# Attention over edges: the links between steps transposed into PSUM with gaps and scanned there, and the last chain of the one-head pass moved behind the sums

**Profiler page.** The page is one execution under the profiler, slowest core; times in us unless marked ns, Lnnn a source line. Parts: engine busy times, 40 slices in busy tenths (PEclk is TensorE's granted clock), DMA queues, the critical chain, the costliest instruction groups (busy, mean ns, idle before and its releaser), DMA issues.

```text
span 3221.2 us, 53736 instructions
## 1 busy us (share of the span) xinstructions
PE 2412.0 (75%) x10312; PEld 1702.2 (53%) x10313; DVE 2190.8 (68%) x6567; ACT 1424.2 (44%) x2912; POOL 2159.4 (67%) x2261
## 2 busy tenths in 40 slices
PE   4799999836556564888888898888888737766775
PEld 3566666524434442566666676666666524444444
DVE  6666666536666667666666645777777638888888
ACT  4222222213333335566666454444444536555552
POOL 4677777457777774777777505777776267777782
PEclk9899999967787876899999999999999968777777
DMA  5555555534444443788888703444445044444451
GB/s 147 184 170 170 169 170 170 129 108 130 129 128 127 126 122 65 248 259 259 266 257 263 178 33 122 130 128 129 129 128 100 27 121 135 136 137 136 136 111 40
DMA packets 241357, 471.46 MB, mean 146 GB/s; under 512 B 51099, under 2 KB 151239, under 8 KB 241212
## 3 DMA queue, kind: packets, MB, share of 16 engines
q0 software_dynamic: 101248, 278.25, 32.6%
q1 hardware_dynamic: 139964, 191.78, 17.8%
HBM read 397.35 MB, written 72.48 MB: 146 GB/s over the span
## 4 chain that ended last, share of the span: by engine, by line
PE 51%; DVE 17%; issue 15%; POOL 6%; DMA 4%; ACT 4%; DVEq 3%; SPq 0%; ACTq 0%; POOLq 0%
PE psum L1217 14%; PE psum L1371 12%; PE psum L1249 10%; DVE acc L1740 5%; PE psum L1510 3%; POOL G L724 3%; PE psum L1238 2%; POOL HT L724 2%; DVE G L2221 2%; DVE G L2157 1%; POOL Q L724 1%; DVE onehot L2137 1%; DVEq L370 1%; DMA HT<-table_gat,srcI 1%; DVEq L1740 1%
## 5 line engine op out<-in xcount | busy, mean ns | idle before, releaser
L1740 DVE TENSOR_TENSOR acc<-acc,psum 128x256 f32 (+2 forms) x2080 | 875.5, 421 | 390.2 <-PE psum L1217 264.9
L1217 PE MATMUL psum<-G,onehot 128*128 128x256 f32 x2496 | 772.4, 405 | 150.4 <-DVE acc L1740 124.9
L1217 PEld LDWEIGHTS psum<-G,onehot 128*128 128x128 f32 x2496 | 428.6, 191 | 383.2 <-DVE acc L1740 287.2
L724 POOL DMA_INDIRECT G<-table_msg,srcI x416 | 395.6, 951 | 172.1 <-issue 90.8
L724 POOL DMA_INDIRECT G<-table_gate,srcI x416 | 408.1, 981 | 146.5 <-issue 89.6
L724 POOL DMA_INDIRECT G<-table_gcn,srcI x416 | 394.4, 948 | 166.0 <-issue 104.2
L1510 PE MATMUL psum<-Q,H 128*128 x832 | 215.7, 406 | 32.8 <-ACT H L1093 32.6
L940 ACT ACTIVATE HT<-HT 128x512 f32<-128x512 f32 x104 | 65.5, 630 | 369.1 <-DVE HT L1749 369.1
L1113 ACT ACTIVATE G<-G 128x1024 f32<-128x1024 f32 x104 | 109.9, 1057 | 268.4 <-DVE G L2221 268.4
L1249 PE MATMUL psum<-w_gate,HT 128*128 128x256 f32 x832 | 218.3, 385 | 0.0
L1371 PE MATMUL psum<-G,onehot 128*128 128x258 f32 (+1 forms) x576 | 214.3, 516 | 4.2 <-DVE G L1972 1.8
(11 more groups left out here) (333 smaller groups left out, 4945.6 us busy)
## 6 DMA issues: line engine op xcount, KB each, us to landing
H<-gate_rows SPq DMA_DIRECT2D x416, 128.0 KB
gate_rows<-HT SPq DMA_DIRECT2D x52, 512.0 KB, 3.4
HT<-dloc_rows SPq DMA_DIRECT2D x52, 512.0 KB, 4.0
gate_rows<-Q SPq DMA_DIRECT2D x46, 512.0 KB, 3.6
H<-dloc_rows SPq DMA_DIRECT2D x26, 512.0 KB, 4.2
HT<-in_edge_attr SPq DMA_DIRECT2D x52, 128.0 KB
G<-table_gcn,srcI POOLq DMA_INDIRECT x416
G<-table_gate,srcI POOLq DMA_INDIRECT x416
```

The source lines that it names most:

```text
L724: pool.indirect_dma_start(out=places[b][:, k, 0:width], out_offset=None, in_=table, in_offset=bass.IndirectOffsetOnAxis(ap=srcI[:, step:st ...
L1217: nc.tensor.matmul(banks[4 + k % 2][:, 0:D], onehot[:, k, :], G[:, k, 0:D], start=True, stop=True).then_inc(ph("mm"), 1)
L1740: nc.vector.tensor_tensor(acc[:, bass.ds(reg, 1), 0:width], acc[:, bass.ds(reg, 1), 0:width], banks[sums_in[k % len(sums_in)]][:, 0:width] ...
```

**Timings so far.**

| what | value |
|---|---|
| median of 3 runs | 3221.19 us |
| lowest and highest | 3217.64 and 3224.58 us |
| the profiled execution's own time | 3222.98 us |
| span of the profiled execution | 3221.2 us |
| PE busy | 2412.0 us, 75% |
| DVE busy | 2190.8 us, 68% |
| POOL busy | 2159.4 us, 67% |
| ACT busy | 1424.2 us, 44% |
| mean granted TensorE clock | 0.884 of full speed |

**Reference program.**

```python
e = jax.nn.leaky_relu(a_src[src] + a_dst[dst], NEG_SLOPE)
m = jax.ops.segment_max(e, dst, num_segments=n)
e = jnp.exp(e - m[dst])
denom = jax.ops.segment_sum(e, dst, num_segments=n)
alpha = e / (denom[dst] + 1e-16)
out = jax.ops.segment_sum(h[src] * alpha[:, :, None], dst, num_segments=n)
```

**Modification.** The two transposes of the step ends now write to PSUM with one free column per head (17 columns for 16 steps), the place of the value that is carried from round to round. DVE copies that value there, and scans from PSUM into `link`. The two copies from PSUM into `link` are gone. The carry is now done ahead of the first scan of a round, and waited for. Other columns of the same bank move by 16. In the one-head pass only, the chain of the last round (`after == 1`) stands behind the 16 sums of the round ahead of it, on TensorE and on DVE; in the eight-head pass it stays between them.

```diff
+                link_rows = banks[7][0:1, 0:2 * 17 * heads].rearrange("p (a h k) -> p a h k", a=2, h=heads)
...
-                    nc.tensor.transpose(banks[7][0:1, 0:n], fwd[0:n, P - 1:P], ident[0:n, 0:n]).then_inc(ph("row_tr"), 1)
-                    nc.tensor.transpose(banks[7][0:1, n:2 * n], both[0:n, 0:1], ident[0:n, 0:n]).then_inc(ph("row_tr"), 1)
+                    nc.tensor.transpose(link_rows[:, 0, :, 1:ROUND + 1], fwd[0:n, P - 1:P], ident[0:n, 0:n]).then_inc(ph("row_tr"), 1)
+                    nc.tensor.transpose(link_rows[:, 1, :, 0:ROUND], both[0:n, 0:1], ident[0:n, 0:n]).then_inc(ph("row_tr"), 1)
...
-                        if after > 0:
+                        if after > 1 or after == 1 and heads > 1:
...
+                    if after == 1 and heads == 1:
+                        sources(g + 1, it + (b + 1) // RING, (b + 1) % RING, True)
+                        end_rows(g + 1)
+                        for half in range(2):
+                            targets(g + 1, tile_of, half, True)
+                        end_cols(g + 1)
+                        maxima(g + 1)
...
+                link_rows = [banks[7][0:1, a * 17 * heads:(a + 1) * 17 * heads] for a in range(2)]
+                carried = link_rows[0].rearrange("p (h k) -> p h k", h=heads)[:, :, 0:1]
...
                 def link_carry():
 
-                    seq.start(nc.vector.tensor_copy(chain[:, 0, :, 0:1], chain[:, 0, :, ROUND:ROUND + 1]))
-
-                def link_ends(g):
+                    seq.done(nc.vector.tensor_copy(carried, chain[:, 0, :, ROUND:ROUND + 1]))
+
+                def link_scans(g):
 
                     dve.wait_ge(*ph.at("row_tr", 2 * g + 2))
-                    made()
-                    seq.start(nc.vector.tensor_copy(chain[:, 0, :, 1:ROUND + 1],
-                                                    banks[7][0:1, 0:n].rearrange("p (h k) -> p h k", h=heads)))
-                    seq.start(nc.vector.tensor_copy(chain[:, 1, :, 0:ROUND],
-                                                    banks[7][0:1, n:2 * n].rearrange("p (h k) -> p h k", h=heads)))
-
-                def link_scans():
-
-                    made()
-                    seq.start(nc.vector.tensor_tensor_scan(ways[0], spanned[0], ways[0], LOW, ALU.add, ALU.max))
-                    seq.start(nc.vector.tensor_tensor_scan(ways[1][:, ::-1], spanned[1][:, ::-1], ways[1][:, ::-1], LOW,
+                    seq.start(nc.vector.tensor_tensor_scan(ways[0], spanned[0], link_rows[0], LOW, ALU.add, ALU.max))
+                    seq.start(nc.vector.tensor_tensor_scan(ways[1][:, ::-1], spanned[1][:, ::-1], link_rows[1][:, ::-1], LOW,
                                                            ALU.add, ALU.max))
...
+                seq.done(nc.vector.memset(banks[7][0:1, 0:2 * 17 * heads], LOW))
...
                     if after > 1:
+                        link_carry()
                         step_forward(g + 1, True)
...
-                        if after > 0:
+                        if after > 1 or after == 1 and heads > 1:
                             j = k if after > 1 else k - LAST_AT
                             if j == 0 and after == 1:
+                                link_carry()
                                 step_forward(g + 1, True)
                                 step_backward(g + 1, True)
-                            if j == 1:
-                                link_carry()
                             if j == 2:
-                                link_ends(g + 1)
-                            if j == 3:
-                                link_scans()
+                                link_scans(g + 1)
...
+                    if after == 1 and heads == 1:
+                        link_carry()
+                        step_forward(g + 1, True)
+                        step_backward(g + 1, True)
+                        link_scans(g + 1)
+                        link_out(g + 1, True)
+                        group_ends(g + 1)
+                        group_forward(g + 1)
+                        group_backward(g + 1)
+                        target_scores(g + 1)
+                        tops(g + 1, bn, True)
+                        with_targets()
                     if after == 1:
                         sloped()
                         exponents(g + 1)
```

More of the change, by code:

```diff
@@ L1307, in end_cols @@
                     for a in range(2):
-                        nc.tensor.transpose(banks[7][0:n, 256 + a:257 + a], joined[:, a * n:(a + 1) * n],
+                        nc.tensor.transpose(banks[7][0:n, 272 + a:273 + a], joined[:, a * n:(a + 1) * n],
                                             ident[0:1, 0:1]).then_inc(ph("col_tr"), 1)
@@ L1314, in maxima @@
                     pe.sem_inc(pe_go, 1)
-                    nc.tensor.transpose(banks[7][:, 264:264 + n], both[0:n, :], ident[0:n, 0:n]).then_inc(ph("back"), 1)
+                    nc.tensor.transpose(banks[7][:, 280:280 + n], both[0:n, :], ident[0:n, 0:n]).then_inc(ph("back"), 1)
                 def targets(g, tile_of, half, reused):
@@ L1337, in rescale @@
                         pe.wait_ge(*ph.at("act_onehot", 2 * g + 1))
-                    nc.tensor.matmul(banks[7][:, 400:400 + heads], onehot_b[2 * b % RING][0:1, 0, :], rho_all[:, 0:heads],
+                    nc.tensor.matmul(banks[7][:, 416:416 + heads], onehot_b[2 * b % RING][0:1, 0, :], rho_all[:, 0:heads],
                                      start=True, stop=True).then_inc(ph("rho_mm"), 1)
@@ L1895, in group_ends @@
                     dve.wait_ge(*ph.at("col_tr", 2 * g + 2))
-                    seq.start(nc.vector.tensor_copy(ends[0:n, :], banks[7][0:n, 256:258]))
+                    seq.start(nc.vector.tensor_copy(ends[0:n, :], banks[7][0:n, 272:274]))
                 def group_forward(g):
@@ L1923, in tops @@
                     own_score = G_b[b][:, :, D] if heads == 1 else scores_b[b]
-                    seq.start(nc.vector.tensor_tensor(top, banks[7][:, 264:264 + n], asd, ALU.max))
+                    seq.start(nc.vector.tensor_tensor(top, banks[7][:, 280:280 + n], asd, ALU.max))
                     seq.start(nc.vector.tensor_tensor(old.unsqueeze(2), chain[:, 0, :, 0:1],
@@ L1979, in ratios @@
                     dve.wait_ge(*ph.at("rho_mm", g + 1))
-                    nc.vector.tensor_scalar(rr, banks[7][:, 400:400 + heads], 1.0, None, ALU.add).then_inc(ph("rescale"), 1)
+                    nc.vector.tensor_scalar(rr, banks[7][:, 416:416 + heads], 1.0, None, ALU.add).then_inc(ph("rescale"), 1)
                 def rescale(g, reg):
@@ L1990, in attention_phase @@
                 parts_of_nodes(ph, heads)
+                seq.done(nc.vector.memset(banks[7][0:1, 0:2 * 17 * heads], LOW))
                 step_forward(0, False)
                 step_backward(0, False)
-                link_ends(0)
-                link_scans()
+                link_scans(0)
                 link_out(0, False)
@@ L2071, in group @@
                             scale(bn, 0)
-                turns(dve, group, lambda low, high: seq.loop(low, high, RING * (2 + 5 + 1 + 8)))
+                turns(dve, group, lambda low, high: seq.loop(low, high, RING * (2 + 3 + 1 + 8)))
                 dve.wait_ge(*ph.at("added", STEPS))
```

**Predicted.** The prediction took gathers on POOL, not DVE, to pace both attention passes. From 3221.2 us it took 1 us for the copies removed in the eight-head pass and 1 us for the moved one-head chain: 3219 us, range 3212 to 3224.

**After the run.** The kernel needs nearly the same time, 0.26% less.

The changed kernel takes 3215.70 us (median of 13 executions, 3209.71 to 3221.60), the kernel before, in executions beside them, 3224.53 us (13 executions, 3217.64 to 3231.25). The ratio is 0.9974, 95% interval 0.9964 to 0.9983. By the ratio that is 8.4 us less, 5.5 to 11.6 by the interval. The profiled execution took 3217.16 us, its span is 3215.4 us.

A forecast was written before the change was run, and what follows sets the result against it.

The forecast's parts named there:

- The gathers pace the one-head pass: One-head loop: POOL's gathers set the pace, not DVE; a gather after a PE release starts after 0.305 us idle.
- The gathers pace the eight-head pass too, so at most 1 of 13 us counts: Eight-head loop: POOL sets the pace, so of at most 13 us from two fewer copies a round 1 us counts.
- The last chain of the one-head pass, moved behind the sums: End of one-head pass: 12 sums fill DVE's 6.02 us hole, the chain then stands alone; saves about 1 us.
- The strongest way to a slower time: Exposed one-head chain takes 4 us more, waited carry 0.15 us each eight-head round: 3229 us; chance slower by over 0.2%: 0.05.

**Why the prediction came near and its reasons did not.**

The prediction said 3219 us, 2 us under the kernel before, with gathers on POOL pacing both attention passes. Measured were 8.4 us less. The measured 3215.70 us lies within the range given, 3212 to 3224, but that is luck more than insight: the range was wider than the whole gain, and the gain came for the larger part from the pass in which the prediction saw almost none. It also passed the 0.2% within which the prediction had put the outcome with a chance of 0.79.

**The gathers pace the one-head pass: right.** The lag of a round behind its gathers stays near 25 us (26.9 in the first round, 22.7 in the last), DVE waits 5.7 us ahead of each round, and four extra copies in each of these rounds cost nothing (ratio to before 0.9963, against 0.9974 without them).

**The gathers pace the eight-head pass too, so at most 1 of 13 us counts: wrong, and this is the step that failed.** The reason given was that POOL stood idle for the same 0.3 us ahead of a gather, whether it was released by PE or not. That shows only that POOL is not held back, not that the work behind it keeps up. It did not: a round took 20.82 us, 16 gathers 20.33 us. At five turns of the loop of three rounds DVE stood idle for 17.1 us in all, a stop that the prediction did not count and that POOL's waits do not show. The lag of a round, from the end of its last gather to its first operation on DVE, grew from 29.7 to 41.7 us within the three buffers, while POOL's gap behind a PE release was 0.33 us in the mean, against 0.305 us where nothing held it. The growth is paid after the last gather, where the pass still needed 55.8 us.

**The main cause of the measured gain is this: two copies less on DVE shorten each eight-head round, and over 25 rounds the lag that is paid at the end falls from 41.7 to 32.8 us.** In the traces of before and after a round took 20.82 and 20.43 us. Averaged over 23 rounds, the stretch with the two copies and the link scans fell from 1.85 to 1.36 us, and the stretch with the carry that is now waited for rose from 2.45 to 2.66 us. So the copies gave 0.49 us a round and the carry took 0.21, and 0.28 x 25 = 7 us of the pass is the change's own. With the links changed alone the kernel took 5.5 us less than before (ratio 0.9983), and the eight-head pass ended 6.4 us sooner after its last gather. With four such copies put into each eight-head round it took 23.5 us more than the changed kernel, 0.91 us a round, while the same copies in the one-head rounds were free.

The granted TensorE clock is not the cause. In the eight-head loop, between 2650 and 3150 us, it was 0.77 before and 0.79 after, but 0.76 with the links changed alone and 0.77 with the four copies in the one-head rounds, and with these two the rounds took 20.59 and 20.47 us and the last lag was 35.4 and 34.8 us. With the old links and the moved chain, at 0.77, they took 20.86 us and the lag was 42.6 us. Between traces with the same eight-head code a round varies by up to 0.16 us, so the 0.40 us of the one pair is not exact.

The profile of the kernel before had the warning, in the busy time of the engines in one window of each pass (PE, PE weight load, DVE, ACT, POOL, then clock and DMA):

```profile
900.00:1000.00 100.00, 59.80 (x273) 41.14 (x274) 63.55 (x277) 33.34 (x87) 76.54 (x78) 0.80 0.44 122
```

```profile
2900.00:3000.00 100.00, 70.39 (x269) 45.03 (x270) 84.25 (x230) 59.01 (x118) 75.77 (x79) 0.79 0.49 137
```

With one head POOL is the busiest engine, 76.54 us of 100 against DVE's 63.55; with eight heads it is DVE, 84.25 against 75.77. The Trainium skill, "Perfetto Trace Analysis", section "Identifying the Most-Contended Engine", says to take the engine with the highest occupancy for the one that limits. In both passes the experiments bear it out: copies on DVE are free where POOL leads and paid in full where DVE leads. The same skill, "VectorE: DVE Perf Modes", section "Rules for kernel authors", advises to cut the number of chained DVE operations rather than their semaphores. The trace agrees as to the number: four copies more, none of them waited for one by one, cost 0.91 us a round. It differs on the waits: one small copy that was moved and is now waited for cost 0.21 us a round here, nearly half of what the two copies gave, so in this kernel a wait is worth counting too.

**The last chain of the one-head pass, moved behind the sums, lets them fill a hole of 6.02 us in which DVE stood still, and then stands alone, about 1 us saved: right mechanism, too small.** The pass ended 2.8 us sooner behind its last gather (31.0 against 33.8 us), and 3.9 us sooner with the move made alone in the kernel before. Two terms were too high. The sums that fill the hole were counted as twelve and put at 0.72 us with their one-hots. The trace before has five sums ahead of the hole, so eleven were left, and they ran at 0.64 us: 7.0 us where the prediction had 8.8. The chain with the transpose ahead of it and the weights behind it was put at 7.2 + 2.0 = 9.2 us, and took 1234.88 - 1226.58 = 8.3 us, with nothing waited for ahead of its first scan. The pass as a whole gained less than the chain: of the 3.7 us by which the next round began sooner (19.89 against 23.58 us after the one before), its own sums gave 0.8 us back: 11.9 against 11.1 us.

**The strongest way to a slower time did not come.** It held that the exposed chain could take 4 us more on a slow TensorE, and that the waited carry could cost 0.15 us a round. The chain took 6.75 us, against 7.5 us for the same operations at the start of the pass. The carry does cost, and more than that: in a round of the loop the first scan starts 0.53 us after the round does (2910.13 to 2910.66), where it was 0.29 us before (2912.42 to 2912.71), and over 23 rounds the first sum comes 0.21 us later. The old carry, which stood ahead of the third sum and was not waited for, gave nothing back: the third sum follows the first by 1.30 us before and by 1.29 us after. But the 0.21 us are less than the 0.49 us that the copies gave.

**What to carry to other kernels.**

A producer that never waits proves nothing about its consumers while buffers lie between them: take the lag from the end of the producer's work for a round to the consumer's first operation, at the first round and at the last. Here a flat lag, with a wait ahead of each round, went with a pass that the producer paced, and four operations more in each round of the consumer cost nothing. A growing lag went with a pass that the consumer paced, and there each operation was worth its time in each round, even though it all showed up after the last transfer. And where a chain must wait for late data, independent work queued behind that wait can be put in front of it: what counts is the wait, less the overlap that the chain loses.

**What the runs showed of the hardware.**

A copy of one row of 128 values from PSUM has a duration of 0.27 us in the timeline, but the next one starts 0.20 us after it: what an operation takes from DVE in a queue of such operations is the distance of starts, and four of them lengthened their own stretch of the eight-head round by 2.15 - 1.36 = 0.79 us, 0.20 us each. The whole round grew by 0.91 us.

The carry of eight values (1x8), copied to PSUM and then waited for before the next scan, has a duration of 0.15 us. In the 18 eight-head rounds of the loop of the changed kernel the scan starts 0.44 to 0.46 us after it (2910.21 to 2910.66 above), but in the seven rounds that are written out ahead of and behind the loop it starts 0.18 to 0.19 us after it. With one head it is 0.37 to 0.38 against 0.17 to 0.18 us. So the same wait was dearer by 0.2 to 0.27 us inside the loop; why was not looked into.

The eight-head rounds 3 to 20 are six passes of a loop of three rounds. At its five turns, ahead of rounds 6, 9, 12, 15 and 18, DVE stood idle for 2.9 to 3.8 us with no release that the trace names. These are the rows of the kernel before, waits of DVE from 2700 to 3100 us:

```profile
DVE Q L1980 <- issue: 17.1, 5, 3.8
DVE Q L1980 <- PE psum L1338: 12.7, 15, 1.1
```

Five of these turns cost 17.1 us, and the lag table shows them as steps (29.1 us at round 5, 33.4 at round 6 before). They stand in the changed kernel too, 16.1 us in five. The other 15 rounds of this window wait 12.7/15 = 0.85 us at this place, so the turns cost 17.1 - 5 x 0.85 = 12.9 us more. That is about all of the 12.0 us by which the lag grew before. It is an estimate from these rows: no kernel without the turns was run, and what DVE does in them was not looked into.
